# First scan stage in pairs of chunks: decay in PSUM, input product on GpSimd, output projection in 128 and two side-by-side 64 columns

### What is the reference?

```python
lam = jax.nn.softplus(log_lambda)                       # (192, 16)
delta = jax.nn.softplus(jnp.einsum('bld,ed->ble', x, Wd) + bd)
Bt = jnp.einsum('bld,nd->bln', x, WB)
Ct = jnp.einsum('bld,nd->bln', x, WC)
A_d = jnp.exp(-delta[..., None] * lam)
B_d = delta[..., None] * Bt[:, :, None, :]
def step(h, inp):
    a, b, c = inp
    h = a * h + b
    return (h, h * c[:, None, :])
...
flat = jnp.swapaxes(ys, 0, 1).reshape(B, L, D * N)
out = jnp.einsum('blk,dk->bld', flat, Wout) + bout      # added to the residual h
```

### Which lines change?

- The decay tiles `a` move from SBUF into PSUM banks 0 and 1, one for each chunk of a pair.
- Work goes in 12 pairs of chunks. The spread of B and the spread of C are separate steps with one buffer each (banks 2, 3 and banks 4, 5). ScalarE copies the spread B to SBUF (`bc`), and GpSimd multiplies it by delta for the pair in one instruction of 576 elements. VectorE does two scans and one output product of 576 elements a pair. `y` has six buffers.
- The projection of 192 columns is split into 128 and 64. For the 128, both chunks of the pair accumulate in bank 6. For the 64, the even chunk writes partitions 0 to 63 of bank 7 and the odd chunk partitions 64 to 127.
- After a group ScalarE copies both banks to SBUF (`acc`), TensorE regroups them to two halves of 96 rows and adds the two parts (`turn`), ScalarE moves them with the bias, and GpSimd adds them to the residual. All of it is done within the first pairs of the next group.

The lines taken out are in the listing above and are marked "..." here:

```diff
 def scan_block(nc, m, w, load, delta, coef, rates):
...
+    PAIRS, YS = 12, 6
+    s = carve(m.scratch[:], {f"{k}{j}": (128, (2, N), F32) for j in range(2) for k in ("b", "h", "bc")}
+              | {f"y{j}": (128, (2, N), F32) for j in range(YS)}
+              | {"acc": (128, (2, N), F32), "turned": (P, (2, N), F32), "select": (128, (2, P), F32),
+                 "pick": (96, (32,), BF16), "picks": (96, (16, 128), BF16)})
+    names = ("act_turn", "pool_turn", "pick", "zero", "select", "spread_b", "spread_c", "copied", "a", "b", "scan", "y",
+             "out", "acc", "turned", "moved", "sum")
     sems = signals(nc, "scan", *names)
     S = dict(zip(names, sems))
     bl = lambda t: t.rearrange("p (b l) -> p b l", l=L)
...
+    part = lambda p: 0 if 2 * p < STATES else 1
+    a = [m.psum[:, j, 0:N] for j in range(2)]
     with nc.Block() as block:
         @block.sync
         def _(sp):
@@ -1174,51 +1178,147 @@
         def _(pe):
             pe.wait_ge(m.loaded, m.due)
             pe.wait_ge(S["pick"], 2)
...
+            pe.wait_ge(S["select"], 4)
+            def pick(q, k):
+                if q < STATES:
+                    return s["pick"][:, 16 * k + q:16 * k + q + 1].broadcast_to([96, 128])
+                return s["picks"][:, 8 * k + q - STATES, :]
+            def spread_b(g, p):
+                pe.wait_ge(S["copied"], PAIRS * g + p + 1)
+                for e in range(2):
+                    last = nc.tensor.matmul(m.psum[:, 2 + e, 0:N], pick(2 * p + e, 0), coef[:, span(g, N)],
+                                            start=True, stop=True)
+                last.then_inc(S["spread_b"], 1)
+            def spread_c(g, p):
+                pe.wait_ge(S["y"], PAIRS * g + p + 2)
+                for e in range(2):
+                    last = nc.tensor.matmul(m.psum[:, 4 + e, 0:N], pick(2 * p + e, 1), coef[:, span(g, N)],
+                                            start=True, stop=True)
+                last.then_inc(S["spread_c"], 1)
+            def out(g, p):
+                pe.wait_ge(S["y"], PAIRS * g + p + 3)
+                y = s[f"y{p % YS}"]
+                for e in range(2):
+                    nc.tensor.matmul(m.psum[:, 6, 0:N], w["Wout"][:, 2 * p + e, 0:128], y[:, e, :],
+                                     start=p == 0 and e == 0, stop=p == PAIRS - 1 and e == 1)
+                for e in range(2):
+                    last = nc.tensor.matmul(m.psum[64 * e:64 * e + 64, 7, 0:N], w["Wout"][:, 2 * p + e, 128:D],
+                                            y[:, e, :], start=p == 0, stop=p == PAIRS - 1)
+                last.then_inc(S["out"], 1)
+            def turn(g):
+                pe.wait_ge(S["acc"], g + 1)
+                nc.tensor.matmul(m.psum[0:P, 6, 0:N], m.identity[:, 0:P], s["acc"][:, 0, :], start=True, stop=True)
+                for k in range(2):
+                    last = nc.tensor.matmul(m.psum[0:P, 7, 0:N], s["select"][:, k, :], s["acc"][:, k, :],
+                                            start=k == 0, stop=k == 1)
+                last.then_inc(S["turned"], 1)
+            def group(i, first, final):
+                for p in range(PAIRS):
+                    spread_c(i, p)
+                    if p + 2 < PAIRS:
+                        spread_b(i, p + 2)
+                    elif not final:
+                        spread_b(i + 1, p + 2 - PAIRS)
+                    if p == 0 and not first:
+                        out(i - 1, PAIRS - 1)
+                    if p == 1 and not first:
+                        turn(i - 1)
+                    if p == 2 and not first:
+                        pe.wait_ge(S["moved"], 2 * i)
+                    if p == 2:
+                        out(i, 0)
+                    if p >= 2:
+                        out(i, p - 1)
+            for p in range(2):
+                spread_b(0, p)
+            group(0, True, False)
+            with pe.Fori(1, GROUPS - 1) as i:
+                group(i, False, False)
+            group(GROUPS - 1, False, True)
+            out(GROUPS - 1, PAIRS - 1)
+            turn(GROUPS - 1)
         @block.scalar
         def _(act):
...
+            act.sem_inc(S["copied"], 1)
             act.wait_ge(S["zero"], 2)
...
+            def accumulated(g):
+                act.wait_ge(S["out"], PAIRS * g + PAIRS)
+                nc.scalar.activation(s["acc"], m.psum[:, 6:8, 0:N], ACT.Copy).then_inc(S["acc"], 1)
+            def move(g, first):
+                act.wait_ge(S["turned"], g + 1)
+                if not first:
+                    act.wait_ge(S["sum"], g)
+                for c in range(2):
+                    nc.scalar.activation(s["turned"][:, c, :], m.psum[0:P, 6 + c, 0:N], ACT.Identity,
+                                         bias=w["bout"][:, c:c + 1]).then_inc(S["moved"], 1)
+            def group(i, first, second):
+                for p in range(PAIRS):
+                    at = PAIRS * i + p
+                    act.wait_ge(S["spread_b"], at + 1)
+                    act.wait_ge(S["b"], at + 1)
+                    nc.scalar.activation(s[f"bc{p % 2}"], m.psum[:, 2:4, 0:N], ACT.Copy).then_inc(S["copied"], 1)
+                    if p == 2 and not first:
+                        accumulated(i - 1)
+                    if p == 3 and not first:
+                        move(i - 1, second)
+                    for e in range(2):
+                        act.wait_ge(S["scan"], 2 * at + e + 1)
+                        own_wait(act, S["act_turn"])
+                        nc.scalar.activation(bl(a[e])[:, :, 1:L], bl(delta[:, part(p), span(i, N)])[:, :, 1:L],
+                                             ACT.Exp, scale=rates[:, 2 * p + e:2 * p + e + 1]).then_inc(S["a"], 1)
+            group(0, True, False)
+            group(1, False, True)
+            with act.Fori(2, GROUPS) as i:
+                group(i, False, False)
+            accumulated(GROUPS - 1)
+            move(GROUPS - 1, False)
+        @block.gpsimd
+        def _(pool):
+            pool.sem_inc(S["b"], 2)
+            def add(g):
+                pool.wait_ge(S["moved"], 2 * g + 2)
+                own_wait(pool, S["pool_turn"])
+                h = m.h[:, :, span(g, N)]
+                nc.gpsimd.tensor_tensor(h, s["turned"], h, ALU.add).then_inc(S["sum"], 1)
+            def group(i, first):
+                for p in range(PAIRS):
+                    at = PAIRS * i + p
+                    pool.wait_ge(S["copied"], at + 2)
+                    pool.wait_ge(S["scan"], 2 * at)
+                    own_wait(pool, S["pool_turn"])
+                    nc.gpsimd.tensor_tensor(s[f"b{p % 2}"],
+                                            delta[:, part(p):part(p) + 1, span(i, N)].broadcast_to([128, 2, N]),
+                                            s[f"bc{p % 2}"], ALU.mult).then_inc(S["b"], 1)
+                    if p == 5 and not first:
+                        add(i - 1)
+            group(0, True)
+            with pool.Fori(1, GROUPS) as i:
+                group(i, False)
+            add(GROUPS - 1)
         @block.vector
         def _(dve):
...
+            for k, v in (("y", 2), ("scan", 2)):
+                dve.sem_inc(S[k], v)
             dve.wait_ge(m.loaded, m.due)
             nc.vector.tensor_copy(s["pick"], w["pick"]).then_inc(S["pick"], 1)
@@ -1227,32 +1327,40 @@
                                   ).then_inc(S["pick"], 1)
             for j in range(2):
...
+                nc.vector.memset(bl(a[j])[:, :, 0:1], 0.0).then_inc(S["zero"], 1)
+            rest = D - 128
+            nc.vector.tensor_copy(s["select"][:, 0, 0:128 - P], m.identity[:, P:128]).then_inc(S["select"], 1)
+            nc.vector.memset(s["select"][:, 0, 128 - P:P], 0.0).then_inc(S["select"], 1)
+            nc.vector.memset(s["select"][:, 1, 0:P - rest], 0.0).then_inc(S["select"], 1)
+            nc.vector.tensor_tensor(s["select"][:, 1, P - rest:P], m.identity[:, 0:rest],
+                                    m.identity[:, rest:2 * rest], ALU.add).then_inc(S["select"], 1)
+            def product(g, p, spare):
+                dve.wait_ge(S["scan"], 2 * PAIRS * g + 2 * p + 4)
+                dve.wait_ge(S["spread_c"], PAIRS * g + p + 1)
+                if spare:
+                    dve.wait_ge(S["out"], PAIRS * g + p - YS + 1)
+                nc.vector.tensor_tensor(s[f"y{p % YS}"], s[f"h{p % 2}"], m.psum[:, 4:6, 0:N], ALU.mult
+                                        ).then_inc(S["y"], 1)
+            def group(i, first):
+                for p in range(PAIRS):
+                    at = PAIRS * i + p
+                    dve.wait_ge(S["b"], at + 3)
+                    dve.wait_ge(S["y"], at + 1)
+                    for e in range(2):
+                        dve.wait_ge(S["a"], 2 * at + e + 1)
+                        nc.vector.tensor_tensor_scan(s[f"h{p % 2}"][:, e, :], a[e], s[f"b{p % 2}"][:, e, :], 0.0,
+                                                     ALU.mult, ALU.add).then_inc(S["scan"], 1)
```

(18 more changed lines are left out.)

### Where does the old version spend its time?

How to read it: one execution, slowest core, us unless ns; L and a number is a source line. 1 busy time by engine, 2 the same in 40 slices (tenths; PEclk the granted TensorE clock), 3 DMA queues, 4 the chain that set the end, 5 groups by cost and what they waited for, 6 DMA issues and landing times. The chain is left out here.

```text
span 3584.5 us, 42818 instructions
## 1 busy us (share of the span) xinstructions
PE 2559.9 (71%) x11238; PEld 1722.9 (48%) x11238; DVE 1679.7 (47%) x3174; ACT 993.6 (28%) x2108; POOL 651.4 (18%) x731
## 2 busy tenths in 40 slices
PE   7873888898899798698665555518999321678864
PEld 4642666653455476355333333317777221357632
DVE  2456444313899623206599999621111386111143
ACT  1242111134333322324644444312222010112201
POOL 0001000100000010000033333241111457112273
PEclk9776666697899899898799999759999655889986
DMA  4133000111000020000000000005454100024386
GB/s 171 40 124 109 0 0 0 48 44 69 0 0 0 27 80 6 17 0 8 3 1 0 0 0 0 6 29 168 155 168 138 48 21 11 0 89 155 116 65 62
DMA packets 78104, 177.50 MB, mean 50 GB/s; under 512 B 31603, under 2 KB 48706, under 8 KB 74114
## 3 DMA queue, kind: packets, MB, share of 16 engines
q1 hardware_dynamic: 57728, 147.86, 12.2%
q0 software_dynamic: 14720, 21.63, 4.9%
q10 hardware_dynamic: 5600, 7.38, 0.6%
HBM read 125.05 MB, written 51.77 MB: 49 GB/s over the span
## 5 line engine op out<-in xcount | busy, mean ns | idle before, releaser
L2663 DVE TENSOR_TENSOR scratch<-scratch,psum 128x384 f32<-128x384 f32 (+1 forms) x128 | 71.0, 554 | 521.4 <-ACT scratch L2637 521.4
L1972 POOL TENSOR_TENSOR scratch<-scratch 128x576 f32<-128x576 f32 x128 | 180.2, 1408 | 661.1 <-DVE scratch L2024 646.0
L2024 DVE TENSOR_TENSOR_SCAN scratch<-scratch 128x864 f32<-128x864 f32 x128 | 262.2, 2049 | 0.7
L1183 PE MATMUL psum<-scratch,weights 128*96 128x288 f32 x768 | 240.1, 438 | 20.2 <-DVE scratch L1249 20.2
L2588 PE MATMUL psum<-scratch,full 128*128 128x192 f32 (+1 forms) x1024 | 210.4, 351 | 46.2 <-ACT scratch L2628 27.6
L1925 PE MATMUL psum<-scratch,identity 128*128 128x288 f32 x768 | 216.5, 419 | 24.3 <-POOL scratch L1972 24.3
L1955 ACT ACTIVATE scratch<-full,rates 128x280 f32 x384 | 174.8, 518 | 124.3 <-DVE scratch L2024 121.6
L2588 PEld LDWEIGHTS psum<-scratch,full 128*128 128x128 f32 (+1 forms) x1024 | 170.9, 195 | 76.5 <-issue 76.5
L452 PE MATMUL psum<-full,weights 96*116 x384 | 136.5, 519 | 82.7 <-DVEq L480 41.7
L2555 POOL DMA_INDIRECT scratch<-rows,scratch x100 | 91.1, 911 | 554.9 <-DMA scratch<-tokens 517.0
L1925 PEld LDWEIGHTS psum<-scratch,identity 128*128 128x128 f32 x768 | 142.5, 197 | 64.3 <-issue 16.2
(11 more groups left out here) (399 smaller groups left out, 4744.4 us busy)
## 6 DMA issues: line engine op xcount, KB each, us to landing
y<-zeros SPq DMA_DIRECT2D x30, 1152.0 KB, 6.9
full<-a_w SPq DMA_DIRECT2D x28, 1152.0 KB, 4.9
full<-a_w SPq DMA_DIRECT2D x28, 576.0 KB
full<-f_Wgu SPq DMA_DIRECT2D x22, 696.0 KB, 4.2
full<-f_W SPq DMA_DIRECT2D x16, 576.0 KB, 4.1
full<-f_Wdown SPq DMA_DIRECT2D x22, 348.0 KB
y<-scratch ACTq DMA_DIRECT2D x50, 144.0 KB, 3.9
scratch<-patches SPq DMA_DIRECT2D x8, 864.0 KB, 4.4
```

The costliest lines, as they stand in the source:

```text
L1183: last = nc.tensor.matmul(m.psum[0:P, 6 + c, 0:N], w["Wout"][:, q, c * P:c * P + P], s[f"y{q % 2}"], start=q == 0, stop=q == CH - 1)
L1972: nc.gpsimd.tensor_tensor(s[f"y{q % 2}"][:, OWN:C, :], s[f"h{q % 2}"][:, OWN:C, :], s[f"c{q % 2}"].broadcast_to([128, C - OWN, N]), ALU.mu ...
L2024: nc.vector.tensor_tensor_scan(flat(s[f"h{q % 2}"]), flat(s[f"a{q % 2}"]), flat(s[f"b{q % 2}"]), 0.0, ALU.mult, ALU.add).then_inc(S["scan" ...
```

### How long did it take before?

| what | value |
|---|---|
| median time of 3 runs | 3601.68 us |
| the profiled execution: its time, its span | 3586.24 us, 3584.5 us |
| mean granted TensorE clock | 0.824 of full speed |
| first to last start of a scan of this stage (192 of them) | 914.1 to 1204.4 us |
| in the 100 us from 1000 to 1100 | PE 92.38, DVE 93.11, ACT 34.17, POOL 0.00 us busy, clock 0.97 |
| input product (line 1235), 192 times | 82.7 us busy, 431 ns each |
| decay (line 1213), 192 times | 101.3 us busy, 528 ns each |
| adding the projection to the residual (line 1254), 16 times | 7.5 us busy, 11.3 us idle before, until the projection ended |

### Did it help?

Change in run time: -0.72%.

The changed kernel takes 3576.77 us (median of 4 runs, 3574.44 to 3580.24) against 3603.8 us before (4 runs, 3596.44 to 3607.28). The ratio is 0.9928, 95% interval 0.991 to 0.9947: faster, by 0.7%. Run again later beside more runs of before, it took 3576.44 us against 3595.49 us, ratio 0.9949 (0.9935 to 0.9962).

A forecast was written before the change was run, and what follows sets the result against it. A chain over two pairs, 2.68 us a pair, was to bound the kernel: groups of 33.5 to 34.5 us against 36.3 save 14 to 22 us, less 2 to 3, about 17 us. Predicted 3584 us, range 3555 to 3603.

The forecast's parts named there:

- the stretch from first to last scan: In the first scan stage, 290.3 us before; eight shorter groups were to save 14 to 22 us of it.
- set-up and tail: Start and end of the first scan stage, forecast to cost 2 to 3 us of the saving.
- a chain over two pairs of chunks: In the first scan stage, output product to later scans and product: 5.35 us, 2.68 us a pair, expected as the bound.
- The halves side by side: TensorE's narrow projections in two column halves: 2.2 us a pair if they overlap, 2.76 us if not.
- The way in which it could have ended slower: Narrow halves one after the other, turn added to full TensorE: 36.7 us a group, about 3608 us; chance of slower 0.12.
- The 36.3 us: Time of a group before the change, against which 33.5 to 34.5 us a group was forecast.

### Why was the prediction right?

**Sign and size.** Forecast were 3584 us and a gain of about 17 us. The kernel took 3576.77 us, 27 us less than before by the first comparison (ratio 0.9928) and 19 us less by the second (0.9949), inside the stated range. In the profiles the stage gives 14.5 us, from 297.1 to 282.6 us. That this lies so near the forecast is in part luck: the stretch from first to last scan lost 22.9 us where 14 to 22 were forecast, and set-up and tail cost 8.3 us where 2 to 3 were.

**The main cause.** Before, two engines were full at the same pace: VectorE at 1.38 us a chunk (two products and a scan) and TensorE at 1.38 us (projection 1.05, spreads 0.33). The change takes work from both at once. Two chunks took 2.76 us and a pair takes 2.63 us, and the end of a group costs 2.2 us in place of 2.7 us, since VectorE no longer drains the projection there. Where TensorE's clock was full, a group of 288 tokens therefore fell from 35.8 to 33.7 us, which over the stage is about 16 of the 22.9 us.

**The clock's part.** The other 7 us or so are TensorE's clock, which the forecast did not name. At each group end of the kernel before TensorE stood still for 2.50 us, and at five of seven its granted clock then fell to half for some 3.5 us. Groups with a fall took about 37.0 us and the two without one 35.8 us, the same in a second profile. The changed kernel has no such gap, and its clock stayed at 1.00 from 950 to 1170 us. That this came with the drain's move into the next group is read from the traces; no run changed it alone.

**Which parts are needed.** With the two narrow projections in the same columns, one after the other, the time from first to last scan was 280.7 us and the whole stage took 297.2 us, as before. With the decay back in SBUF it was 294.3 us, against 267.4 us with all of the change and 290.3 us before. These two parts are needed. With the input product back on VectorE it was 282.5 us, but in that kernel each scan waits for the output product just ahead of it, since it reuses its `h` buffer, and a pair takes 2.90 us for that reason. With a third `h` buffer an estimate from the same durations is 2.64 us. So it isn't shown that GpSimd's help is needed: work over pairs relieves VectorE by itself, since a product of 576 elements takes 0.66 us until the next instruction starts and two of 288 took 0.70 us.

**The new bound.** The forecast said that neither engine would set the pace, but a chain over two pairs of chunks: output product, spreads on the in-order TensorE, ScalarE's copy, GpSimd's product, two scans and a product, 5.35 us. Measured were 5.25 us, and GpSimd is what the scans wait for (59.6 us). That the chain is the cause was shown by issuing the spread of B ahead of the spread of C, which had made it wait for the output product: with this alone the pair fell from 2.63 to about 2.3 us, the scans' stretch to 245.9 us and the kernel to 3558.6 us.

**The halves side by side.** The forecast left open whether the two narrow projections of a pair overlap. They do: the four narrow records of a pair took 0.71 us side by side and 1.19 us in the same columns. The Trainium skill (TensorEngine Tiling (Array Packing), Key Properties) states that different tiles can run matmuls in parallel; these runs agree, for fp32 operands with different moving data on the same rows.

**The way in which it could have ended slower.** The halves one after the other were to cost 36.7 us a group and 3608 us. With them in the same columns the kernel took 3595.72 us, which is still not slower than before (ratio 0.9989). That rival was priced too high: TensorE needed 2.68 us a pair and not 2.76, and a group took 35.3 us and not 36.7.

**The mis-sized term.** Set-up and tail were put at 2 to 3 us together; they cost 8.3 us. The first scan starts 1.7 us later after the stage's first cast, since it needs a copy and a GpSimd product first, and at the end drain, turn, moves and the addition on GpSimd lie behind one another (10.2 us after the last scan's start against 3.6). The group itself came out at 33.7 us, in the forecast 33.5 to 34.5. The 36.3 us that the forecast put against it are 290.3 / 8; from group to group the mean before was 36.8 us, clock falls included.

**What else the forecast did not see.** It took GpSimd's 1.41 us and the scan's 0.75 us as if they could always overlap. They can here because a scan reads its decay from PSUM. With the decay in SBUF one scan at each of seven group ends took 3.20 us in place of 0.74 while GpSimd worked, and the kernel took 3607.17 us, ratio 1.0026. The Trainium skill (SBUF — State Buffer, Who interferes with whom) states that a VectorE instruction with two SBUF inputs and a GpSimd instruction that reads SBUF exclude each other, and that one with at most one SBUF input, outside the two-port modes, does not contend. The runs agree: the held scans began while GpSimd worked and ended 0.6 us after it, and with the decay in PSUM none of the 192 took more than 0.76 us. The lock is not exact in the trace: a GpSimd product that began 0.43 us before the end of such a scan became only 0.22 us longer (1.63 us). So the move of the decay, which looks like a detail of placement, is what lets GpSimd work beside the scans without holding them.

**What stays open.** 5 to 13 us of the timed gain show in no profiled stage. The two profiles of before differ by 10 us outside the stage themselves, 3073.4 and 3083.3 us, and those of after lie between.

### What carries over to other kernels?

Where two engines are full at the same pace, relieving one gives little (with TensorE's share left as long as it was, the ratio was 0.9989); change both, and then look for the chain that the new hand-overs make. On an in-order engine issue the work with the longest path behind it first: swapping two steps of two matmuls each here gave nearly as much in the stage (21.5 us) as the whole change (22.9 us). Look at the granted clock behind each gap of TensorE, since a gap can cost more than its own length: 2.50 us of standing still cost up to 1.2 us more here. When GpSimd reads SBUF beside VectorE, give VectorE's instructions at most one SBUF input, and count at full length, with the 0.19 us behind it, the instruction on which the next one depends.

### What did the runs show of the hardware that I had not expected?

- A scan with both inputs in SBUF was held until two GpSimd instructions in a row were done, 3.20 us instead of 0.74, at each of seven group ends, though typical scans kept their duration (median 757 ns): the mean of a group hides it, the maximum shows it.
- VectorE let 0.19 us pass between a product's end and a scan that depended on it, while independent instructions began before the one ahead had ended (scans of 0.74 us start 0.66 us apart).
- A scan reading one input from PSUM was not slower than one from SBUF alone, 744 against 751 ns, nor was the exponential that writes PSUM, 495 against 528 ns.
- After the same gap of 2.50 us TensorE's granted clock fell to half at five group ends (at two it did not), in both profiles of the kernel before.
